# Centring moved to GpSimd and weight choice moved to transfers in an attention and expert kernel

### What does this kernel compute?

```
x = x + attention(layernorm(x), ctx, mask)           # 32 batches x 64 tokens x 256, 64 context rows each
n = layernorm(x)
top = argmax(softmax(n @ Wg.T))                      # two experts, one chosen per token
out0 = gelu(n @ W0a.T + b0a) @ W0b.T + b0b           # 256 -> 512 -> 256
out1 = relu(n @ W1a.T + b1a) @ W1b.T + b1b
x = x + where(top == 0, out0, out1)
```

### What does the change do?

The gate weights come to one partition, are subtracted there, and a product with a row of ones spreads the difference over 128 partitions. The bias loads are issued by SyncE after some of the input loads. GpSimd centres the tiles of x instead of ScalarE. The weights that a slot uses are copied by transfers from SBUF to SBUF, in three buffers, instead of by ScalarE in two. The probabilities have eight buffers instead of four, their transposes one place for each pair of tiles. Four tiles of SBUF (x2n, hid, out_sb, part) lie over the raw weights wi and wo, and the orders of work of all engines are written anew. The diff, cut to its core:

```diff
-        gate_rows = sb("gate_rows", [P, E, D])
+        gate_rows = sb("gate_rows", [1, E, D])
+        gate_row = sb("gate_row", [1, D])
+        ones_f = sb("ones_f", [1, P])
-        wi_sel = sb("wi_sel", [P, 2, 2, KC, F], F32R)
+        wi_sel = sb("wi_sel", [P, WI_BUFS, 2, KC, F], F32R)      # WI_BUFS = 3
-        probs = sb("probs", [P, 4, S])
-        probs_t = sb("probs_t", [P, 2, P])
+        probs = sb("probs", [P, 8, S])
+        probs_t = sb("probs_t", [P, NT // 2, P])
+        x2n = wi[:, 0].rearrange("p (s t d) -> p s t d", s=2, t=TILES)
+        hid = wi[:, 1].rearrange("p (q c n) -> p q c n", q=2, c=2)
+        out_sb = wo[:, 0:2 * TILES].rearrange("p (s t) d -> p s t d", s=2)
+        part = wo[:, 2 * TILES:3 * TILES]
...
+            def load_biases():                                   # SyncE, after load_ctx(1)
+                sp.dma_start(b_in_sb[:, :], b_in).then_inc(b_in_loaded, 16)
+                sp.wait_ge(raw_zero, 1)
+                for i in (0, 32):
+                    sp.dma_start(b_out_raw[i:i + 1], b_out).then_inc(b_out_loaded, 16)
+            def choose_weights(u):                               # SyncE
+                if u < WI_BUFS:
+                    sp.wait_ge(wi_lo_done, E)
+                    sp.wait_ge(bias_ready, 2)
+                else:
+                    sp.wait_ge(first_done, 2 * (u - WI_BUFS + 1))
+                    sp.wait_ge(curve_done, 2 * (u - WI_BUFS + 1))
+                    sp.wait_ge(hid_done, 2 * (u - WI_BUFS + 1))
+                sp.dma_start(wi_sel[:, u % WI_BUFS:u % WI_BUFS + 1].bitcast(F32),
+                             wi_all[:, bass.ds(expert_of[u], 1)].bitcast(F32)).then_inc(wi_chosen[u % WI_BUFS], 16)
+                sp.dma_start(bias_sel[:, u % WI_BUFS:u % WI_BUFS + 1], act_bias[:, bass.ds(expert_of[u], 1)]
+                             ).then_inc(bias_chosen[u % WI_BUFS], 16)
...
             choose(0)
             reload(0)
+            choose_weights(0)
             choose(1)
+            choose_weights(1)
             reload(1)
             choose(2)
             reload(2)
+            choose_weights(2)
...
+            def centre(t):                                       # GpSimd
+                pool.wait_ge(aggr_done, t + 1)
+                if t >= 4:
+                    pool.wait_ge(xc_turned, (t - 4) // 2 + 1)
+                pool.tensor_scalar(xc[:, t % 4], x_sb[:, t], -1.0, mean_var[:, t, 0:1], ALU.mult, ALU.add
+                                   ).then_inc(xc_done, 1)
...
             def second_norm(s):
                 pool.wait_ge(reloaded[s % SLOT_BUFS], 16 * (s // SLOT_BUFS + 1))
                 if s >= 2:
                     pool.wait_ge(x2_turned, s - 1)
+                else:
+                    pool.wait_ge(wi_lo_done, E)
...
             scatter(3)                                           # GpSimd's order
+            centre(12)
+            centre(13)
+            centre(14)
+            centre(15)
             first_scale(ATT[4])
             second_scale(ATT[2])
+            scatter(4)
             second_norm(0)
-            scatter(4)
             scatter(5)
...
-            def choose_weights(u):                               # ScalarE
-                act.wait_ge(wi_lo_done, E)
-                expert, start = choice.take(u)
-                if u >= 2:
-                    act.wait_ge(first_done, 2 * (u - 1))
...
-                act.copy(bias_sel[:, u % 2:u % 2 + 1], act_bias[:, bass.ds(expert, 1)])
-                act.copy(wi_sel[:, u % 2:u % 2 + 1], wi_all[:, bass.ds(expert, 1)].bitcast(F32)).then_inc(wi_chosen, 1)
-            def centre(t):
...
-                act.activation(xc[:, t % 4], x_sb[:, t], ACT.Identity, bias=mean_var[:, t, 0:1], scale=-1.0
-                               ).then_inc(xc_done, 1)
...
             wi_hi(0)                                             # ScalarE's order
             wi_hi(1)
+            add_square(4)
+            add_square(5)
             add_up(ATT[1])
+            add_square(6)
+            add_square(7)
             exps(8)
             exps(9)
-            centre(13)
+            keep_xc_t(6)
             exps(10)
-            centre(14)
-            keep_xc_t(6)
-            add_square(4)
-            centre(15)
-            add_square(5)
             exps(11)
-            add_square(6)
-            add_square(7)
+            keep_xc_t(7)
             keep_probs_t(ATT[3])
-            keep_xc_t(7)
-            choose_weights(0)
...
-            act.dma_start(gate_rows[:, :, :], gate_w.to_broadcast([P, E, D])).then_inc(gate_loaded, 16)
+            act.dma_start(gate_rows[:, :, :], gate_w).then_inc(gate_loaded, 16)
...
+            def keep_gate():                                     # VectorE
+                dve.wait_ge(gate_spread, 1)
+                dve.tensor_copy(gate_diff[:, :], ps_read[0][:, 0:D]).then_inc(gate_diff_ready, 1)
...
+            def spread_gate():                                   # TensorE
+                pe.wait_ge(ones_f_ready, 1)
+                pe.wait_ge(gate_row_done, 1)
+                pe.matmul(ps_read[0][:, 0:D], ones_f[:, :], gate_row[:, :], start=True, stop=True).then_inc(gate_spread, 1)
...
             first_product(0, 1)                                  # TensorE's order
-            keep_warm(40)
+            keep_warm(39)
             pe.wait_ge(total_done, 4)
             turn_x2n(1)
-            keep_warm(16)
+            second_product(0, 0)
             first_product(1, 0)
             pe.wait_ge(x2t_lo_done, 2)
             turn_x2n(2)
             first_product(1, 1)
-            second_product(0, 0)
             second_product(0, 1)
```

More of the change, by code:

```diff
@@ L154, in xattn_ffn @@
         reloaded = [sem(f"reloaded{i}") for i in range(SLOT_BUFS)]
-        wi_chosen = sem("wi_chosen")
+        wi_chosen = [sem(f"wi_chosen{i}") for i in range(WI_BUFS)]
+        bias_chosen = [sem(f"bias_chosen{i}") for i in range(WI_BUFS)]
         stored = [sem(f"stored{i}") for i in range(2)]
@@ L172, in xattn_ffn @@
         penalty_ready = sem("penalty_ready")
+        ones_f_ready = sem("ones_f_ready")
+        gate_row_done = sem("gate_row_done")
+        gate_spread = sem("gate_spread")
         gate_diff_ready = sem("gate_diff_ready")
@@ L332, in _ @@
             reload(4)
+            choose_weights(4)
             choose(5)
+            choose_weights(5)
             reload(5)
@@ L398, in _ @@
                                pattern=[[1, P]], channel_multiplier=-1).then_inc(before_ready, 1)
+            centre(0)
+            centre(1)
             first_scale(ATT[0])
+            centre(2)
+            centre(3)
+            centre(4)
+            centre(5)
             first_scale(ATT[1])
+            centre(6)
+            centre(7)
             first_scale(ATT[2])
+            centre(8)
             second_scale(ATT[0])
+            scatter(0)
+            centre(9)
+            centre(10)
+            centre(11)
             first_scale(ATT[3])
-            scatter(0)
+            scatter(1)
             second_scale(ATT[1])
-            scatter(1)
             scatter(2)
             scatter(3)
+            centre(12)
+            centre(13)
+            centre(14)
+            centre(15)
             first_scale(ATT[4])
             second_scale(ATT[2])
+            scatter(4)
             second_norm(0)
-            scatter(4)
             scatter(5)
@@ L427, in _ @@
             scatter(13)
+            second_norm(3)
+            second_norm(4)
             scatter(14)
@@ L481, in exps @@
                     act.wait_ge(shift_done, A.a + 1)
-                if t >= 4:
-                    act.wait_ge(probs_turned, att_of_tile(t - 4).a + 1)
-                act.activation(probs[:, t % 4], score_ps(t), ACT.Exp, bias=shift[:, t:t + 1], scale=rstd[:, t:t + 1],
+                if t >= 8:
+                    act.wait_ge(probs_turned, att_of_tile(t - 8).a + 1)
+                act.activation(probs[:, t % 8], score_ps(t), ACT.Exp, bias=shift[:, t:t + 1], scale=rstd[:, t:t + 1],
                                accum_out=row_sum[:, t:t + 1]).then_inc(exps_done, 1)
@@ L488, in keep_probs_t @@
                 act.wait_ge(probs_turned, A.a + 1)
-                if A.a:
-                    act.wait_ge(read_done, A.t0)
-                act.copy(probs_t[:, 0:A.n // 2], ps_score[:, 256:256 + A.n * S]).then_inc(probs_t_done, 1)
+                act.copy(probs_t[:, A.t0 // 2:A.end // 2], ps_score[:, 256:256 + A.n * S]).then_inc(probs_t_done, 1)
             def add_square(t):
@@ L669, in _ @@
             bend(4, 0)
+            keep_x2t(5)
+            keep_hi(4, 0)
             bend(4, 1)
-            keep_x2t(5)
-            choose_weights(5)
-            keep_hi(4, 0)
+            keep_hi(4, 1)
             bend(5, 0)
             keep_x2t(6)
-            keep_hi(4, 1)
-            choose_weights(6)
             bend(5, 1)
             keep_hi(5, 0)
+            bend(6, 0)
+            keep_x2t(7)
             keep_hi(5, 1)
```

(103 more changed lines are left out.)

168 lines of the change are left out of this document (67 added, 101 removed).

### Where does the old version spend its time?

The page is one execution under the profiler, slowest core; times in us unless marked ns, Lnnn a source line. Parts: engine busy times, 40 slices in busy tenths (PEclk is TensorE's granted clock), DMA queues, the critical chain, the costliest instruction groups (busy, mean ns, idle before and its releaser), DMA issues.

```text
span 110.9 us, 3110 instructions
## 1 busy us (share of the span) xinstructions
PE 97.0 (87%) x1080; PEld 90.3 (81%) x1080; DVE 72.6 (65%) x219; ACT 77.9 (70%) x189; POOL 58.1 (52%) x79
## 2 busy tenths in 40 slices
PE   3947998988989999978989999989999999999800
PEld 4936787857977986957989999979999999999700
DVE  6414878968896797959699476748196674252710
ACT  0724995998998999796998799779397724565000
POOL 2923030586836775787067774498357117444060
PEclk9996799999999999999999999999999999999995
DMA  1899999997222131532240233512511102202011
GB/s 50 249 264 390 422 378 404 387 368 288 90 54 91 34 116 48 157 136 101 81 114 3 72 125 110 157 45 80 127 64 47 53 0 95 95 6 95 0 47 47
DMA packets 8835, 15.22 MB, mean 137 GB/s; under 512 B 1266, under 2 KB 5362, under 8 KB 8564
## 3 DMA queue, kind: packets, MB, share of 16 engines
q1 hardware_dynamic: 6944, 10.52, 27.7%
q0 software_dynamic: 1536, 4.23, 10.8%
q10 hardware_dynamic: 340, 0.27, 1.7%
HBM read 10.79 MB, written 4.23 MB: 135 GB/s over the span
## 4 chain that ended last, share of the span: by engine, by line
PE 44%; ACT 16%; SPq 11%; DMA 10%; issue 7%; DVE 6%; ACTq 1%; POOLq 1%; POOL 1%; DVEq 0%
DMA x_sb<-x 10%; PE ps_y L1143 7%; PE ps_y L1135 7%; PE ps_y L1137 7%; PE ps_hid L1096 6%; PE ps_hid L1098 6%; PE ps_hid L1102 6%; ACT wi_sel L462 3%; SPq L273 3%; ACT square L499 3%; SPq L270 3%; ACT probs L484 2%; SPq L267 2%; SPq L279 2%; PE ps_turn L1071 2%
## 5 line engine op out<-in xcount | busy, mean ns | idle before, releaser
L1004 PE MATMUL ps_y<-zeros 128*128 128x128 bf16 x329 | 24.2, 234 | 1.7 <-POOL ident L387 1.7
L381 POOL DMA_INDIRECT out<-out_sb,slot_rows x16 | 16.7, 1046 | 15.6 <-DVE out_sb L816 7.9
L1004 PEld LDWEIGHTS ps_y<-zeros 128*128 128x128 bf16 x329 | 22.1, 106 | 2.5 <-DVE zeros L854 1.6
L809 DVE TENSOR_TENSOR hid_lo<-hid,hid_hi 128x512 fp32r<-128x512 f32 x18 | 12.7, 708 | 10.7 <-ACT hid_hi L547 10.2
L367 POOL DMA_INDIRECT routed<-rows,place x16 | 16.4, 1023 | 5.4 <-issue 4.5
L1135 PE MATMUL ps_y<-wo_all,hid_hi 128*128 (+1 forms) x72 | 17.9, 282 | 0.0
L1137 PE MATMUL ps_y<-wo_all,hid_hi 128*128 (+1 forms) x72 | 17.9, 282 | 0.0
L375 POOL TENSOR_SCALAR x2n<-slot_rows 128x256 f32<-128x256 f32 x16 | 10.6, 667 | 9.5 <-DMA slot_rows<-routed 9.4
L547 ACT CAST hid_hi<-hid 128x512 fp32r<-128x512 f32 x18 | 11.2, 623 | 6.1 <-DVE hid L799 3.6
L1096 PE MATMUL ps_hid<-x2t_hi,wi_sel 128*128 128x256 f32 x56 | 14.2, 290 | 0.3 <-DVE hid L799 0.3
L799 DVE SCALAR_TENSOR_TENSOR hid<-ps_hid,bias_sel,curve 128x256 f32<-128x256 f32 x28 | 12.0, 475 | 3.8 <-ACT curve L527 3.6
(11 more groups left out here) (95 smaller groups left out, 194.3 us busy)
## 6 DMA issues: line engine op xcount, KB each, us to landing
slot_rows<-routed SPq DMA_DIRECT2D x8, 260.0 KB, 2.9
x_sb<-x SPq DMA_DIRECT2D x8, 256.0 KB, 8.5
ctx_t_sb<-ctx_t SPq DMA_DIRECT2D x8, 256.0 KB, 7.0
ctx_sb<-ctx SPq DMA_DIRECT2D x8, 256.0 KB, 9.2
wi<-w_in SPq DMA_DIRECT2D x1, 1024.0 KB, 8.8
wo<-w_out SPq DMA_DIRECT2D x1, 1024.0 KB, 12.2
gate_rows<-gate_w ACTq DMA_DIRECT2D x1, 256.0 KB, 6.6
routed<-rows,place POOLq DMA_INDIRECT x16, 2.7
```

The source lines that it names most:

```text
L381: pool.indirect_dma_start(out, bass.IndirectOffsetOnAxis(ap=ids, axis=0), out_sb[:, s % 2, t], None).then_inc(stored[s % 2], 16)
L809: dve.tensor_tensor(hid_lo[:, q], hid[:, q], hid_hi[:, q].bitcast(F32), ALU.subtract).then_inc(hid_lo_done, 1)
L1004: pe.matmul(ps_y[1][:, 0:P], zeros[:, :], zeros[:, :], start=True, stop=True)
```

### What were the times without the change?

| what | value |
|---|---|
| median of 3 runs | 114.0 us (113.51 to 114.26) |
| the profiled execution | 112.75 us, span 110.9 us |
| mean granted clock of TensorE | 0.973 |
| busy: PE, PEld, DVE, ACT, POOL | 97.0, 90.3, 72.6, 77.9, 58.1 us |
| moved by DMA | 15.22 MB |

### Faster or slower?

Run time went up by 2.6%.

The kernel after took 117.17 us (median of 4 runs, 116.28 to 118.51), the kernel before 114.13 us beside it. The ratio is 1.0259 with a 95% interval of 1.0166 to 1.0353: slower by 3.0 us, where 4.5 us faster was forecast. Ratios here leave out executions more than 1.5% above the fastest of their kernel; medians do not.

The account below looks back on a forecast made before the run. From 90 to 100 us TensorE's feed-forward products were taken as their own limit, so only an earlier start helps. Gains of 2.7, 1.0 and 0.8 us sum to 4.5 us: 114.0 - 4.5 = 109.5 us, range 106.3 to 113.0 us.

Parts of the forecast that it names:

- The dense stretch sets its own pace: From 90 to 100 us TensorE's feed-forward products limit themselves; only an earlier start of the stretch moves the end; no size.
- Relief of ScalarE starts the second slot 2.7 us sooner: Centrings of tiles 8 to 15 leave ScalarE's queue around squares of tiles 2 to 7: 4.0 us, counted as 2.7 us.
- Sixteen fillers are 1.0 us of TensorE's time to be won: On TensorE, the 16 filler matmuls ahead of the second slot's product go, which wins 1.0 us.
- Two copies off ScalarE are 0.8 us more: Two weight copies taken out between the first slots relieve ScalarE of 3.8 us, counted as 0.8 us.
- The way to be slower that was named: First two megabytes delay second slot's scatters and reload, centrings hold up scatters: 117 us; slower by over 1%: chance 0.07.

### Why the forecast of a gain was wrong

The main cause of the slowdown is the weight transfers: seven megabytes from SBUF to SBUF on the DMA engines that carry the chain of scatter and reload, which feeds the feed-forward products. With TensorE's clock held by added fillers (small matmuls in its waits), leaving out the four later transfers alone took the ratio to the kernel before from 1.0139 (1.0084 to 1.0194) to 0.9970 (0.9927 to 1.0014), 1.9 us. With the centrings of tiles 12 to 15 back on ScalarE and the last slot's transposes later besides, leaving them out took 1.0043 (1.0006 to 1.0080) to 0.9936 (0.9892 to 0.9980), 1.2 us. The second cause is TensorE's clock: fillers alone took the kernel after from 117.17 to 115.72 us, 1.4 us by ratio, with intervals that overlap a little (1.0166 to 1.0353 and 1.0084 to 1.0194). The third is GpSimd's order: with the fillers in, giving the four centrings back to ScalarE and moving the last slot's transposes took 1.0139 to 1.0043, 1.1 us. The change had cost 3.0 us. The transfers come out largest in the first pair; the 1.2 us of the second is no more than the other two, so their order is not settled. Leaving the transfers out without added fillers was not run.

**The dense stretch sets its own pace: right as far as it was said.** The prediction took it that from 90 to 100 us TensorE is busy all of the time, so that only what comes earlier can move the end. That stretch is as dense after the change (10.00 of 10 us). But the products ahead of it wait for rows: from 58 to 90 us TensorE lacked 0.55 us of work before and 1.56 us after. So the end does not move with the start of the dense stretch alone.

**Relief of ScalarE starts the second slot 2.7 us sooner: failed.** This is the step on which the forecast rested, 2.7 of its 4.5 us. ScalarE was relieved: its last square of tiles 4 to 7 ended at 27.79 us instead of 33.98 us. But the scale behind it on GpSimd began at 33.99 us instead of 34.07 us. Before, GpSimd had waited 2.57 us for that square; after, it did not wait but centred tiles 12 to 15 from 28.38 to 32.50 us, and then ran the first scale of the last group. From the scatter of tile 3 to the second slot's normalisation passed 20.74 us, 2.5 us more than the 18.20 us of before. The prediction had deducted GpSimd's own time from the gain with a lump; it should have followed GpSimd's written order, in which these centrings stand ahead of the very scale that was to come sooner. Giving them back to ScalarE brought the second slot 1.2 us sooner (20.74 to 19.59 us from the scatter of tile 3), and 1.8 us with the clock held (20.45 to 18.67 us).

**Sixteen fillers are 1.0 us of TensorE's time to be won: wrong sign.** In the kernel before they ran while the second slot's operands were split, and the clock stayed at 1.00. Without them TensorE stood still 1.14 us and then ran twelve products and their bias at half clock, 3.14 us instead of 1.71 us. The same happened in the attention stage: waits of 1.84 and 1.19 us for GpSimd's centrings, with fillers for less than these waits, then a clock of 0.59 and 0.55. Filling these stretches, with no other change, made every execution faster than the fastest of the kernel after. The Trainium skill, TensorE: Matmul & The Clock Gate, section "What's actually happening", says that TensorE's default state is throttled and that activity releases it; the trace agrees (0.41 us of work from 28 to 30 us, then 0.59).

**Two copies off ScalarE are 0.8 us more: not seen, and their replacement cost more later.** For the later transfers the prediction asked only whether the weights land in time, and found three buffers enough; TensorE was indeed not seen waiting for weights. That they share the DMA engines with scatters it said of the first two alone. In the kernel before 5.3 us passed from the last scatter to the normalisation of slot 5, and 6.9 us in the kernel after. With the fillers a megabyte was issued at 65.93 us, just ahead of the reload of slot 5 at 68.02 us, and it took 7.9 us; without the four transfers it took 5.2 us. From 58 to 90 us TensorE lacked 1.56 us of work in the kernel after, and none with the fillers in and the four transfers left out. The Trainium skill, DMA: Bandwidth & Descriptors, section "Issuing engines are not separate DMA queues", states that transfers issued from different engines run on the same 16 DMA engines and interleave; the trace agrees: the scatters, issued by GpSimd, landed after a median of 2.7 us before and 4.0 us after, and after 3.5 us with the fillers and 2.8 us without the four transfers besides. The reload stands behind the megabyte in SyncE's own issues, too; no run separated that from the sharing.

**The way to be slower that was named came true in kind, and its number by luck.** The prediction gave 117 us for transfers that delay scatters and reload of the second slot and centrings that hold up scatters, and 0.07 to any slowdown of over 1%. Its own terms, 8 us lost against 4.5 us won, give 117.5 us. The time was 117.17 us, but with nothing won and 3 us lost. The centrings did hold up the scatters, but the transfers that are shown to cost are the four later ones, which meet the rows of the last slots, not of the second; the first three were in no run left out without copies in their place, so what they cost is open.

**What else was tried.** Putting the weight choice back on ScalarE as copies took 121.01 us (ratio 1.0607): TensorE then lacked 7.5 us of work from 30 to 58 us. So undoing a part in an order written without it is no measure of that part; leaving the work out was. Moving the last slot's transposes later, or restoring the old order of the first slots, each alone, did not show beyond the spread of 4.2 and 1.7 us between the executions of these kernels. All the repairs together with the four transfers left out took 112.82 us, ratio 0.9936 (0.9892 to 0.9980): even then 0.7 us was won, not 4.5 us, so most of the forecast gain did not exist in this order. The second slot's normalisation then still stands 18.67 us behind the scatter of tile 3, against 18.20 us before. In both it starts right behind the scatter of tile 9 on GpSimd, with no wait for rows. GpSimd's new order puts the first slot's normalisation between the scatters of tiles 4 and 5, and the four scatters of tiles 4 to 7 take 6.4 us from start to end, 4.9 us before. That this is what eats the gain is read from the timelines and was not run. Another place for the transfers among SyncE's issues was not tried.

### What carries over to other kernels?

When work moves to an idle engine, write down that engine's order around the place and see what the moved work now stands ahead of; an engine that waits 2.6 us for the thing to be sped up has only that to give, and here 4.1 us of new work went in. Price a transfer not by whether it lands in time but by which short, critical transfers it shares the engines with just then. In a kernel that keeps TensorE's clock with fillers, every new wait needs its filler again, and a spread of times that follows the granted clock is a sign that one is missing. Compare places in two executions from an event that both share: the start of the span moved by 1.4 us against the work here, enough to hide a real gain of 1.2 us.

### What was not expected of the hardware?

- A low mean clock does not cost by itself. The kernel before took 113.62 us at a mean of 0.952 and 114.48 us at 0.991; the kernel after took 116.28 us at 0.960 and 118.51 us at 0.925. That it depends on where the clock falls, on a chain or in slack, would fit; no run separated it.
- GpSimd's centring of tiles 12 to 15 took 4.12 us, 1.03 us each, where earlier pairs took 0.93 us for two. VectorE then ran long subtractions of two SBUF operands (1.21 us each). The Trainium skill, SBUF — State Buffer, section "SBUF: two separate sides", says that VectorE and GpSimd share a port pair as an exclusive lock, which an operation of VectorE with two SBUF inputs takes; the longest centring, 1.71 us, beside such a subtraction agrees, though no run separated them.
- Behind the weight transfers issued at 46.08 and 49.29 us in the kernel after, the DMA engines stood at a share of 0.97 to 1.01 from 50 to 54 us and moved about 400 GB/s, copies from SBUF to SBUF for the most part. The loads from HBM between 10 and 20 us ran at the same rate (402 GB/s).
